# Rotary projections shared by head pairs, values begun in the attention of the second half, and the projection ahead of the router in three rounded passes

## The diff under test

`queries` works on pairs of heads. The rotary columns of two heads (2 x 64) share one product of 128 output rows, and the swap of halves is done by VectorE with three multiplies a head (64, 32 and 32 partitions) instead of one. The weights come in two unequal blocks (1024 and 640 columns) instead of two of 1024, the rounded plain queries have two buffers, and ScalarE takes all latents where VectorE took half.

In the second half, `contexts` makes the values of its first six sequences (EARLY_B = 6, 384 of 512 columns) in the last four steps, four heads a step in f32, and ScalarE puts them where the rotary queries were (`qr`). `merge` of that half rounds and splits these from there and multiplies only the other 128 columns. In both halves the product with W_o waits for the values head by head, and the sum is written over the residual.

`route` rounds and splits Wo and the turned rows and projects in three passes; two turned tiles have buffers, and the tile after next is turned between the two halves of a projection. The loads of `route` on the sync engine keep their order.

```diff
+EARLY_B = (UNITS - SLOTS) // 2
...
+        UK, WIDTH = (2 * QC, QC), (2 * QC + KVC, QC + KVC)
+        hw = [sb(f"hw{i}", [P, WIDTH[i]]) for i in range(2)]
+        w = [pair(f"w{i}", [P, WIDTH[i]]) for i in range(2)]
+        qn = [pair(f"qn{i}", [P, HT]) for i in range(2)]
+        hw_in, hw_free = (s.hw_in0, s.hw_in1), (s.hw_free0, s.hw_free1)
...
-                def split_weights(h, side):
-
-                    v.wait_ge(s.w_hi, h + 1)
-                    v.tensor_tensor(w[side][1][:], hw[side][:], w[side][0][:], ALU.subtract).then_inc(s.w_lo, 1)
-                    v.wait_ge(s.w_lo, h + 1)
-                    v.sem_inc(s.hw_free, 1)
-
-                split_weights(0, 0)
-
-                def body(h, side, follows):
-                    v.wait_ge(s.qn_hi, h + 1)
-                    v.tensor_tensor(qn[1][:], ps[0][:], qn[0][:], ALU.subtract).then_inc(s.qn_lo, 1)
+                def split(side, cols, count):
+
+                    v.wait_ge(s.w_hi, count)
+                    v.tensor_tensor(w[side][1][:, cols], hw[side][:, cols], w[side][0][:, cols], ALU.subtract).then_inc(s.w_lo, 1)
+
...
+                def split_qn(side, count):
+
+                    v.wait_ge(s.qn_hi, count)
+                    v.tensor_tensor(qn[side][1][:], ps[NOPE[side]][:], qn[side][0][:], ALU.subtract).then_inc(s.qn_lo, 1)
+
+                def turn(p, side):
+
+                    first = side * R
+                    for to, at_row, n, k in ((0, 0, R, 0), (R, R // 2, R // 2, 1), (R + R // 2, 0, R // 2, 1)):
+                        rows = slice(first + at_row, first + at_row + n)
+                        op = v.tensor_tensor(qr[to:to + n, :, at(2 * p + side), :].rearrange("p b h q -> p b (h q)"),
+                                             ps[TURNED][rows, :].rearrange("p (b q) -> p b q", q=LQ),
+                                             cst.rope_q[rows, k, :].unsqueeze(1).broadcast_to([n, HALF_B, LQ]), ALU.mult)
...
+                def body(p, follows):
+                    split_qn(0, 2 * p + 1)
+                    v.wait_ge(s.rope_done, p + 1)
+                    turn(p, 0)
                     if follows:
-                        split_weights(h + 1, 1 - side)
-                    v.wait_ge(s.rope_done, h + 1)
-
...
-                    v.tensor_tensor(qr[:, :, at(h), :].rearrange("p b h q -> p b (h q)"),
-                                    ps[1][:].rearrange("p (b q) -> p b q", q=LQ),
-                                    cst.rope_q[:].rearrange("p (b q) -> p b q", q=LQ), ALU.mult).then_inc(s.rope_free, 1)
-                    v.wait_ge(s.qa_done, 2 * h + 2)
-                    v.tensor_copy(qa[:, 1, :, at(h), :].rearrange("p b h q -> p b (h q)"),
-                                  ps[3][:].rearrange("p (b q) -> p b q", q=LQ)).then_inc(s.qa_free, 1)
-
-                each_head(v, body)
+                        split(0, slice(0, UK[0]), 3 * p + 4)
+                    split_qn(1, 2 * p + 2)
+                    turn(p, 1).then_inc(s.rope_free, 1)
+                    if follows:
+                        split(0, slice(UK[0], WIDTH[0]), 3 * p + 5)
+                        release(0, 3 * p + 5)
+                        split(1, slice(0, WIDTH[1]), 3 * p + 6)
+                        release(1, 3 * p + 6)
...
+                def body(p, follows):
+                    round_qn(p, 0)
                     if follows:
-                        act.wait_ge(s.qa_free, 2 * h + 2)
-                        split_weights(h + 1, 1 - side)
-                    act.wait_ge(s.qa_done, 2 * h + 1)
-                    act.activation(qa[:, 0, :, at(h), :].rearrange("p b h q -> p b (h q)"),
-                                   ps[2][:].rearrange("p (b q) -> p b q", q=LQ), ACT.Copy).then_inc(s.qa_free, 1)
-
-                each_head(act, body)
+                        act.wait_ge(s.rope_done, p + 1)
+                        split(0, slice(0, UK[0]), p * 16 + 32)
+                    round_qn(p, 1)
+                    take(p, 0)
+                    if follows:
+                        act.wait_ge(s.qa_done, 4 * p + 2)
+                        split(0, slice(UK[0], WIDTH[0]), p * 16 + 32)
+                    take(p, 1)
...
-                def body(h, side, follows):
-                    part = lambda m: [z[:, m * P:(m + 1) * P] for z in w[side]]
...
                     qc = [[z[:, m, :] for z in qcT] for m in range(QCC)]
-                    pe.wait_ge(s.w_lo, h + 1)
-                    pe.wait_ge(s.qn_lo, h + 1)
-                    product(ps[0][:], [part(m) for m in range(QCC)], qc).then_inc(s.nope_done, 1)
-                    pe.wait_ge(s.rope_free, h + 1)
-                    product(ps[1][:], [part(3 + m) for m in range(QCC)], qc).then_inc(s.rope_done, 1)
-                    pe.wait_ge(s.qn_lo, h + 2)
-                    pe.wait_ge(s.qa_free, 2 * h + 2)
-                    for c in range(CC):
-                        product(ps[2 + c][:], [part(6 + c)], [[z[:] for z in qn]]).then_inc(s.qa_done, 1)
+                    part = lambda side, first, n: [[z[:, first + m * P:first + (m + 1) * P] for z in w[side]] for m in range(n)]
+
+                    def nope(side):
+                        product(ps[NOPE[side]][:], part(side, 0, QCC), qc).then_inc(s.nope_done, 1)
+
+                    def to_latents(side):
+                        pe.wait_ge(s.qn_lo, 2 * p + side + 2)
+                        for c in range(CC):
+                            product(ps[QA[side][c]][:], part(side, UK[side] + c * P, 1), [[z[:] for z in qn[side]]]).then_inc(s.qa_done, 1)
+
+                    pe.wait_ge(s.w_lo, 3 * p + 1)
+                    pe.wait_ge(s.qn_lo, 2 * p + 1)
+                    nope(0)
+                    pe.wait_ge(s.rope_free, p + 1)
+                    product(ps[TURNED][:], part(0, QC, QCC), qc).then_inc(s.rope_done, 1)
+                    pe.wait_ge(s.w_lo, 3 * p + 3)
+                    nope(1)
+                    pe.wait_ge(s.qa_free, 4 * p + 1)
+                    to_latents(0)
...
+                def take_values(h):
+
+                    act.wait_ge(s.v_done, h + 1)
+                    act.activation(qr[:, 0:EARLY_B, h, :], ps[LAT[h % 2]][:, 0:EARLY_B * LQ].rearrange("p (b q) -> p b q", q=LQ), ACT.Copy)\
+                        .then_inc(s.v_taken, 1)
...
+                    if early and not latents:
+                        for h in range(4 * k, 4 * k + 2):
+                            take_values(h)
                     act.wait_ge(s.shifted, u + 1)
                     act.activation(sc[:], sc[:], ACT.Exp).then_inc(s.exp_done, 1)
+                    if early and not latents:
+                        for h in range(4 * k + 2, 4 * k + 4):
+                            take_values(h)
                     act.wait_ge(s.turned, u + 1)
...
+                def values(h):
+
+                    pe.wait_ge(v_in[h % SLOTS], (h // SLOTS + 1) * 16)
+                    if h >= 2:
+                        pe.wait_ge(s.v_taken, h - 1)
+                    for c in range(CC):
+                        mm = pe.matmul(ps[LAT[h % 2]][:, 0:EARLY_B * LQ], wv[h % SLOTS][:, c * P:(c + 1) * P], qa[:, c, 0:EARLY_B, h, :],
+                                       start=(c == 0), stop=(c == CC - 1))
+                    mm.then_inc(s.v_done, 1)
+
...
+                    elif early:
+                        pe.wait_ge(s.out_taken, 2 * u + 2)
+                        pe.wait_ge(s.lat_taken, last + 2)
+                        for h in range(4 * k, 4 * k + 2):
+                            values(h)
                     scores(u)
                     if more:
                         latents(u + 4, k % 2, range(5, 14))
+                    elif early:
+                        for h in range(4 * k + 2, 4 * k + 4):
+                            values(h)
                     turn_probabilities(u)
...
                 def split_values(h, i):
+                    part = lambda k, cols: oT[k][:, at(h), cols].rearrange("p h m -> p (h m)")
+                    if DONE_B:
+                        v.wait_ge(s.e_hi, h + 1)
+                        v.tensor_tensor(part(1, soon).rearrange("p (b q) -> p b q", q=LQ),
+                                        qr[:, 0:DONE_B, at(h), :].rearrange("p b h q -> p b (h q)"),
+                                        part(0, soon).rearrange("p (b q) -> p b q", q=LQ), ALU.subtract)
                     v.wait_ge(s.o_hi, h + 1)
-                    v.tensor_tensor(oT[1][:, at(h), :].rearrange("p h m -> p (h m)"), ps[4 + i][:],
-                                    oT[0][:, at(h), :].rearrange("p h m -> p (h m)"), ALU.subtract).then_inc(s.o_lo, 1)
+                    v.tensor_tensor(part(1, late), ps[4 + i][:, late], part(0, late), ALU.subtract).then_inc(s.o_lo, 1)
 
...
                 def take_values(h, i):
+                    part = lambda cols: oT[0][:, at(h), cols].rearrange("p h m -> p (h m)")
+                    if DONE_B:
```

(161 more changed lines are left out.)

33 lines of the change are left out of this document (20 added, 13 removed).

## The computation

```python
# x: (16, 64, 1024), context: (16, 512, 1024), 16 heads, HD 128, R 64, KVC 256, QC 384
kv_c = kv @ W_kvc
q_c = q @ W_dq                                   # q is the normed x
q_nope = q_c @ W_uq                              # 128 per head
q_rope = _rope(q_c @ W_qr)                       # 64 per head
k_nope, v, k_rope = kv_c @ W_uk, kv_c @ W_uv, _rope(kv_c @ W_kr)
scores = (q_nope . k_nope + q_rope . k_rope) * scale   # only keys seg_id-8 .. seg_id
out = softmax(scores) . v
x = x + out @ W_o                                # end of block 1
x = x + self_attention(_layernorm(x)) @ Wo.T + bo      # block 2; this Wo is in_wo2
scores = _sigmoid(_layernorm(x) @ gate_w)        # router of block 3, top 6 of 32 experts
```

## The kernel as it stood

| | us |
|---|---|
| median of 3 runs | 3597.43 |
| lowest and highest | 3592.25, 3601.46 |
| profiled execution, time | 3593.84 |
| profiled execution, span | 3592.2 |
| TensorE busy | 3314.1 (92%) |
| VectorE busy | 2174.8 (61%) |
| ScalarE busy | 1601.2 (45%) |
| GpSimd busy | 758.6 (21%) |
| mean granted TensorE clock | 0.952 |

### One profiled run, no edit

The page is one execution under the profiler, slowest core; times in us unless marked ns, Lnnn a source line. Parts: engine busy times, 40 slices in busy tenths (PEclk is TensorE's granted clock), DMA queues, the critical chain, the costliest instruction groups (busy, mean ns, idle before and its releaser), DMA issues. The chain is left out here.

```text
span 3592.2 us, 60087 instructions
## 1 busy us (share of the span) xinstructions
PE 3314.1 (92%) x19590; PEld 2902.8 (81%) x19590; DVE 2174.8 (61%) x3482; ACT 1601.2 (45%) x2926; POOL 758.6 (21%) x884
## 2 busy tenths in 40 slices
PE   7999997799696999989499999999999999999997
PEld 6788776688665999945488888888888999999986
DVE  4466533466434666512677664577777777777777
ACT  3233322233221233321366653555566656666665
POOL 0144200144201322111033321111111111222222
PEclk9999998899598999879699999999999999999998
DMA  2533332333034545343377766577777778888887
GB/s 98 158 119 114 103 118 101 103 120 102 18 126 129 168 145 154 97 155 137 111 224 226 230 209 201 188 240 246 245 245 241 246 249 249 260 271 266 261 286 262
DMA packets 228984, 648.40 MB, mean 181 GB/s; under 512 B 26416, under 2 KB 78032, under 8 KB 228848
## 3 DMA queue, kind: packets, MB, share of 16 engines
q1 hardware_dynamic: 192608, 532.16, 44.0%
q0 software_dynamic: 34128, 110.29, 12.6%
q10 hardware_dynamic: 2112, 4.19, 0.3%
HBM read 575.71 MB, written 70.93 MB: 180 GB/s over the span
## 5 line engine op out<-in xcount | busy, mean ns | idle before, releaser
L1971 PE MATMUL bank<-e_xT,e_gu_hi 128*128 128x512 f32 (+8 forms) x3344 | 710.2, 354 | 8.2 <-DVE e_xT L1792 4.5
L1782 DVE TENSOR_TENSOR e_gu_lo<-raw,e_gu_hi 128x1024 fp32r<-128x1024 f32 x446 | 537.0, 1224 | 131.9 <-ACT e_gu_hi L1870 127.5
L1971 PEld LDWEIGHTS bank<-e_xT,e_gu_hi 128*128 128x128 f32 x3344 | 563.6, 189 | 55.3 <-issue 5.8
L1870 ACT ACTIVATE e_gu_hi<-raw 128x1024 fp32r<-128x1024 f32 x446 | 462.4, 1053 | 123.1 <-DMA raw<-in_e_w 70.3
L1973 PEld LDWEIGHTS bank<-e_xT,e_gu_lo 128*128 128x128 f32 x3344 | 436.2, 191 | 14.5
L1973 PE MATMUL bank<-e_xT,e_gu_lo 128*128 128x256 f32 (+8 forms) x3344 | 440.6, 274 | 0.0
L1782 DVE TENSOR_TENSOR e_dn_lo<-raw,e_dn_hi 128x1024 fp32r<-128x1024 f32 x240 | 294.2, 1226 | 101.4 <-ACT e_dn_hi L1870 95.6
L1986 PE MATMUL bank<-e_dn_hi,e_hT 128*128 128x512 f32 (+1 forms) x780 | 317.4, 407 | 10.0 <-POOL e_wcol L1708 7.9
L1988 PE MATMUL bank<-e_dn_hi,e_hT 128*128 128x512 f32 (+1 forms) x780 | 309.5, 397 | 0.0
L1987 PE MATMUL bank<-e_dn_lo,e_hT 128*128 128x512 f32 (+1 forms) x780 | 309.1, 396 | 0.0
L1870 ACT ACTIVATE e_dn_hi<-raw 128x1024 fp32r<-128x1024 f32 x240 | 252.6, 1052 | 37.8 <-DMA raw<-in_e_w 24.4
(11 more groups left out here) (312 smaller groups left out, 6230.5 us busy)
## 6 DMA issues: line engine op xcount, KB each, us to landing
raw<-in_e_w SPq DMA_DIRECT2D x686, 512.0 KB, 4.3
h_raw<-in_heads_w SPq DMA_DIRECT2D x96, 512.0 KB, 3.8
a_cT<-in_ctxT SPq DMA_DIRECT2D x32, 1024.0 KB, 6.5
q_hw<-in_head_w SPq DMA_DIRECT2D x32, 512.0 KB, 3.5
m_raw<-in_wo SPq DMA_DIRECT2D x64, 256.0 KB, 2.6
tmp_kvr<-c_row SPq DMA_DIRECT2D x32, 384.0 KB, 7.1
q_x<-in_x SPq DMA_DIRECT2D x8, 512.0 KB, 3.5
m_wv<-in_head_v SPq DMA_DIRECT2D x32, 128.0 KB, 2.0
```

The lines of the kernel that those rows point to most:

```text
L1782: v.tensor_tensor(w_at(j)[1][:], raw_at(j)[:], w_at(j)[0][:], ALU.subtract).then_inc(s.w_lo, 1)
L1870: act.activation(w_at(j)[0][:], raw_at(j)[:], ACT.Copy).then_inc(s.w_hi, 1)
L1971: pe.matmul(out[:, :, 0:n], w[0][:, k, :], xT[:, k, :, 0:n], start=(k == 0), stop=False)
```

## A guess before measuring

The prediction took TensorE to set the pace of the query stage, the merge's values and the projection ahead of the router. Its terms, 25 + 14 + 0 + 12 + 2 = 53 us less, gave 3544 us, range 3520 to 3569.

## On the chip

| | before | after |
|---|---|---|
| median, us | 3597.99 (4 runs) | 3542.86 (4 runs) |
| lowest, highest | 3592.25, 3601.46 | 3537.43, 3547.81 |
| profiled execution, time and span | 3593.84, 3592.2 | 3537.43, 3535.8 |

A forecast was written before the change was run, and what follows sets the result against it.

The forecast's parts named there:

- five terms: Whole kernel: queries 25, early values in the merge 14, their added products 0, router projection 12, waiting per head 2 us.
- Queries: Query stage: 39 passes a pair instead of 48 save 33 us, a late second head returns 9; net 24 to 25.
- Merge: Second half's merge: value products on 64 records fall from 30.5 to about 16 us, 14 us less.
- The last four steps: Second half's attention: added value products cost time at the low clock or lift the clock; put at zero.
- both ways it could go: Last attention steps: products cost 10 us and overhang gaps by some 4 us a step, or lift the clock, shortening other work.
- The projection ahead of the router: `route`: three rounded passes instead of f32 gain 17 us over tiles, a later start loses 5; net 12 us.
- the steady gain: `route`, per row tile: 17.3 us falls to near 14.8, 2.4 us over seven tiles, 17 us.
- the start: `route`: second tile's split precedes the weights' sixteen, so second projection starts near 1584.5 instead of 1579.3, 5 us lost.
- the forecast's 14.8: `route`: us per row tile at which the store and bias round on GpSimd may hold the faster projection.
- Waits per head: Merges: waiting for values per head instead of for all of them gives 2 us.

## Afterwards

### Why the time was close and two terms of it were not

The forecast was 3544 us and the kernel took 3542.86. Its direction and its total held, its mechanism for the merge too, and in the main that for the queries. Two of its five terms were off by 11 to 13 us each, in opposite directions.

**Main cause of the result.** Half of it comes from the values made early. Without them the kernel took 3567.88 us, 0.9924 of before, instead of 0.9848: about 27 us. In the traces they are the 13.0 us in the last four steps of the second half's attention and nearly 14 of the 15.7 us in the merge behind it. About 23 us come from the shared rotary products: with the query stage of before it took 3566.61 us, 0.9913. The rest is small: 3.5 to 4 us from the merges' waits per head, about 1 us from the three-pass projection, and 1.9 us in the self attention, which the change does not touch.

**Queries, forecast 24 to 25 us, measured 23 to 24.** The step was: 39 passes instead of 48 save 2.0 us a pair, and the second head's split, late behind a turn, gives 0.6 back. A pair went from 10.90 to 9.61 us, 1.29 less, 0.76 given back, so 20.6 us over 16 pairs. The 2 to 3 us beyond that have two places. In the first half the first query product starts 1.2 us earlier (49.40 instead of 50.58 us), behind a rotary table of a quarter of the size. In the second half before the change, the first head was granted 0.76 of full speed and took 7.19 us instead of 5.45; after the change the first pair was granted full speed. The wait for the second head's split had the forecast size, but not only the forecast reason: what stood ahead of the split was, right behind the turn, the weights' split of 0.96 us. Swapping the two brought the pair to 9.26 us, so the order is 0.35 of the 0.76 us. The rest is still the same wait: 0.39 us longer than two plain passes, as ScalarE's rounding (0.58 us) and VectorE's split (0.69 us) follow one another behind the second head's product.

**Merge, forecast 14 us and part of 2, measured 15.7.** ScalarE and VectorE set about 0.85 us a head there (0.52 + 0.28 us on ScalarE, 0.56 + 0.28 on VectorE), and value loads add waits of up to 2 us. With the early values made but not used this merge took 120.7 us instead of 107.1, so 13.6 us are theirs: right in mechanism and size.

**The last four steps, forecast 0, measured 13.0.** This term failed. The forecast knew the stretch's clock of 0.50 and both ways it could go: products that overhang the gaps by 4 us a step, or a clock that they lift. It set the two against each other and took the middle. The runs decide: with the products made and thrown away, the last 80 us of that attention were granted 0.86 instead of 0.50, its last four steps took 70.0 us instead of 82.7 without the products, and the kernel 3553.28 instead of 3567.88 us. Nor do the products overhang much at that clock. The eight records of values behind the scores took 2.79 us, inside a softmax wait that was 3.9 us long before. In three of the four steps the values ahead of the scores do not hold them up either: the scores start within 0.2 us of the moment when their keys are ready. In the first, whose values' weights land late (TensorE waited 2.58 us for them), the scores start 3.7 us after it. The Trainium skill, in "TensorE: Matmul & The Clock Gate", section "HAM oscillation — how this bites in real kernels", tells of a loop whose products come in short bursts between waits for loads, so that each burst starts at the lower clock. The trace agrees in part: here the waits were mostly for VectorE, and the clock did not rise between them, with 53.3 us busy of 80 at 0.50 throughout, against 68.1 of 80 at 0.86 with the early values. The Trainium skill says on the same page, "TensorE: Matmul & The Clock Gate", in its section "Part 1: The HAM clock gate (the "warmup" mystery)", that the gate knows two levels only; the products of 0.28 and 0.41 us within one step agree, and 0.86 is then a mixture of them.

**The projection ahead of the router, forecast 12 us, measured 0.8.** This term failed too, in both of its parts: in the steady gain and in the start. The steady gain was put at 2.4 us a tile over seven; a tile went from 17.3 to 15.3 us, and from the second projection to the last gate the stage gained 10.1 us instead of 17. The half microsecond beyond the forecast's 14.8 fits the wait for the row tile, though no run isolates it: its load is issued only when the tile before has its residual, behind the load of the next residual, and TensorE stood for it before five turns, 4.7 us in all. The start was put at a loss of 5 us and lost 9.2: the second projection begins 35.8 us into the stage instead of 26.7. The second row tile's load was issued about where it was before, 14.8 us into the stage, in program order behind Wo and eight more transfers, of which one held the sync engine for 8.00 us and one for 5.54. From the load's issue to the second projection the forecast allowed 16.9 us and it took 21.0: 5.3 until TensorE turned the tile, 4.9 for the turn (1.97 us at the lower clock) and the first splits of the weights behind it, and 10.8 for the first projection. That the start and not the rest of the loop ate the gain is shown: with the second tile loaded ahead of Wo the first projection started 10.6 us into the stage instead of 25.0 and the stage took 178.5 us instead of 195.4. With the whole stage put back as it was before, it took 197.2 us.

**Waits per head, forecast 2 us for both merges.** A small miss the other way. In the first merge they stand alone, and from its first value product to its last rounded product it took 2.0 us less. The second merge, in the kernel without the early values, took 121.3 us instead of the 122.8 of before, 1.5 less; with the values made and not used it took 120.7, 2.1 less.

**What the total hides.** A forecast of 53 us met 55 because +13 and -11 cancelled, and that was luck. Its terms, not its sum, say what was understood: the queries, the merge and the waits per head held to within some 2 us each, and the two that hang on what keeps TensorE's clock up or lets its first product start did not.

### What to carry to other kernels

Where TensorE sits at the low clock because it waits for short chains of other engines, work moved into its gaps can cost less than nothing: price the stretch at both levels, and look for work to put there before looking for work to remove. When a loop is made faster by splitting its operands, check what must now be there before its first pass; here one tile's load behind 4 MB of weights took back 9.2 of the 10.1 us that seven faster projections gave. And cut the span at common events before believing a total that agrees.

### What the runs showed of the hardware that was not expected

- The same last four steps settle into different patterns of the clock. With the early products the second half's attention took 285.7 and 285.8 us in two kernels and 289.6 to 291.4 us in four others that changed nothing in it. All of that stands in the last four steps: 70.0 us in the two, 74.1 to 75.6 in the four. The granted clock of the last three 20 us windows was 0.83, 0.91 and 0.77 or 0.78 in the two and 0.76 in each window of the four. What picks the pattern is not known. So 5 us of a difference between kernels can be this and nothing else. From the kernel with the `route` of before:

```profile
893.60:913.60 20.00, 17.68 (x89) 13.99 (x88) 10.76 (x22) 6.37 (x15) 7.13 (x9) 0.76 0.16 49
913.60:933.60 20.00, 18.00 (x93) 15.01 (x94) 10.44 (x22) 6.38 (x15) 3.52 (x5) 0.76 0.12 38
933.60:953.60 20.00, 17.04 (x79) 13.34 (x78) 7.50 (x17) 6.04 (x11) 0.00 (x0) 0.76 0.00 1
```

- A VectorE multiply of 512 columns takes the same time on 32 or 64 partitions as on 128, where it took 691 to 692 ns before. The forecast had priced it so. All instructions that write the rotary queries, after:

```profile
L197 DVE TENSOR_TENSOR a_qr<-bank,a_rope_q x96: 681/688/697, 53.9 to 662.1; 32x512 f32 x56, 64x512 f32 x28, 32x512 f32<-32x512 f32 x8, 64x512 f32<-64x512 f32 x4
```

The columns are the least, median and greatest ns. Three such ops a head instead of one of 692 ns are what the shared product costs VectorE.
